# The last layer of a four-layer kernel, image by image instead of half by half

**Profile.** How to read it: one execution, slowest core, us unless ns; L and a number is a source line. 1 busy time by engine, 2 the same in 40 slices (tenths; PEclk the granted TensorE clock), 3 DMA queues, 4 the chain that set the end, 5 groups by cost and what they waited for, 6 DMA issues and landing times.

```text
span 227.5 us, 2747 instructions; the slowest of 8 cores (223.0 to 227.5 us)
## 1 busy us (share of the span) xinstructions
PE 201.3 (89%) x1020; PEld 118.7 (52%) x1020; DVE 163.2 (72%) x315; ACT 93.4 (41%) x154; POOL 13.6 (6%) x21
## 2 busy tenths in 40 slices
PE   0889997999799579899999899999998999899970
PEld 0615586476266369626567754488873342244420
DVE  2442565967957998795894925086983999999991
ACT  2127676144343945714239922002025074357320
POOL 8000000000000001003000000000000000000030
PEclk9999999999999965999999999999999999999997
DMA  6994000000000000000000000000000000220004
GB/s 123 281 281 163 0 1 0 3 1 0 0 3 0 0 0 3 0 0 3 0 1 0 3 0 0 0 3 0 0 0 0 0 0 0 50 46 0 0 19 177
DMA packets 3650, 6.61 MB, mean 29 GB/s; under 512 B 880, under 2 KB 1840, under 8 KB 3632
## 3 DMA queue, kind: packets, MB, share of 16 engines
q1 hardware_dynamic: 3632, 6.38, 9.7%
HBM read 4.80 MB, written 1.05 MB: 26 GB/s over the span
## 4 chain that ended last, share of the span: by engine, by line
PE 57%; DVE 25%; ACT 6%; issue 5%; DMA 3%; SPq 2%; POOL 0%; DVEq 0%; ACTq 0%
PE psO L642 13%; PE psN L784 9%; PE psN L972 5%; PE psO L607 5%; PE psN L607 4%; PE psN L764 3%; DMA pwT<-in_pwT 3%; DVE xc L1537 3%; PE psO L709 3%; DVE samp L1927 3%; DVE GQt L1825 2%; PE psM L619 2%; PE psM L590 2%; PE psN L728 2%; DVE GTs L1850 2%
## 5 line engine op out<-in xcount | busy, mean ns | idle before, releaser
L642 PE MATMUL psO<-samp,w 128*128 128x512 f32 x72 | 33.2, 600 | 0.0
L764 PE MATMUL psN<-GQt,xq 64*128 64x144 f32 x192 | 18.4, 332 | 3.7 <-DVE GQt L1825 2.2
L642 PEld LDWEIGHTS psO<-samp,w 128*128 128x128 f32 x72 | 12.8, 190 | 13.2 <-issue 12.3
L1291 ACT ACTIVATE samp<-psN,vec 128x512 f32<-128x512 f32 x20 | 13.8, 688 | 13.1 <-PE psN L972 13.1
L764 PEld LDWEIGHTS psN<-GQt,xq 64*128 64x128 f32 x192 | 15.4, 218 | 6.9 <-issue 4.4
L1071 ACT ACTIVATE samp<-psN 128x576 f32<-128x576 f32 x24 | 14.7, 648 | 5.2 <-PE psN L764 4.9
L1107 ACT ACTIVATE xn<-x,gst 128x1024 f32<-128x1024 f32 x4 | 5.0, 1252 | 21.7 <-DVE gst L1419 21.7
L562 POOL TENSOR_TENSOR gst<-gst,neg_half 128x1 f32<-128x1 f32 x8 | 4.8, 606 | 144.2 <-DVE gst L1399 144.2
L810 PE MATMUL psN<-img,w 128*128 128x512 f32 x28 | 13.1, 605 | 0.2 <-DVE img L1680 0.2
L1825 DVE STREAM_TRANSPOSE GQt<-GTs 128x576 f32<-128x576 f32 x16 | 12.2, 768 | 0.1
L1850 DVE TENSOR_TENSOR GTs<-hf 128x576 f32<-128x576 f32 x16 | 11.7, 735 | 0.1
(11 more groups left out here) (206 smaller groups left out, 388.4 us busy)
## 6 DMA issues: line engine op xcount, KB each, us to landing
w<-in_w SPq DMA_DIRECT2D x2, 576.0 KB, 8.1
out<-yout SPq DMA_DIRECT2D x4, 256.0 KB, 2.7
x2p<-in_r SPq DMA_DIRECT2D x1, 576.0 KB, 10.9
xin<-in_x SPq DMA_DIRECT2D x2, 256.0 KB, 3.2
xin<-in_x SPq DMA_DIRECT2D x1, 512.0 KB, 6.6
xin<-xc SPq DMA_DIRECT2D x2, 256.0 KB, 3.7
tab<-in_tab SPq DMA_DIRECT2D x1, 430.0 KB, 6.3
kh_w<-in_kh SPq DMA_DIRECT2D x1, 320.0 KB, 7.9
```

What stands on the lines that cost most here:

```text
L642: last = mm(dst[:, h, :], wgt[:, k, :], rhs(h, k), start=(k == 0), stop=(k == K9 - 1))
L764: last = mm(pair(s, u)[:, g, :].rearrange("p (k r c) -> p k r c", k=K9, c=SW)[:, :, :, cols], xQ[rows, t, a, e, :], w[rows, e, :, :, cols] ...
L1291: nc.scalar.activation(out, bank(m)[0:out.shape[0]], fn, **kw).then_inc(l3_act, 1)
```

**Starting point.**

| what | value |
| --- | --- |
| time, median of 3 runs | 230.62 us (230.16 to 231.42) |
| profiled execution: time, span of its slowest core | 229.24 us, 227.5 us |
| spans of the eight cores | 223.0 to 227.5 us |
| TensorE products busy | 201.3 us, 89% of the span |
| TensorE weight loads busy (they overlap the products) | 118.7 us, 52% |
| VectorE busy | 163.2 us, 72% |
| ScalarE busy | 93.4 us, 41% |
| mean granted TensorE clock of that core | 0.972 |

**Task.**

```python
h = _pw(x, proj_in_w, proj_in_b)                 # 1x1 convolution, 128 -> 128 channels
x1, x2 = h[:, :C2], h[:, C2:]                    # 64 channels each
x_conv = _pw(relu(_pw(x1, cb_w1, cb_b1)), cb_w2, cb_b2)
kh = tanh(_pw(_dw(x2, hk_dw_w, ..., 0, PAD), hk_pw_w, hk_pw_b))      # 7 taps along a row
attn_h = _fsa(x2, kh, HEADS, axis=3)             # five weighted taps, summed
kv = tanh(_pw(_dw(attn_h, vk_dw_w, ..., PAD, 0), vk_pw_w, vk_pw_b))  # 7 taps along a column
attn = _fsa(attn_h, kv, HEADS, axis=2)
s_sig = sigmoid(einsum('bc,bcn->bn', at.mean(-1), xc) / C2)[:, None, :]
spatial_map = s_sig * xc
c_sig = sigmoid(einsum('bcn,bn->bc', at, xc.mean(1)) / N)[:, :, None]
channel_map = c_sig * at
out = _pw(concatenate([spatial_map, channel_map], axis=1), proj_out_w, proj_out_b)
```

**Change tried.** A tile of the last layer now holds one image in 512 columns: partitions 0 to 63 are the 64 channels of its upper 16 rows, partitions 64 to 127 those of its lower 16 rows. The index that chose the half now chooses the image, so image 0 runs through each stage ahead of image 1.

- The input product and first taps of image 0 no longer wait for image 1's normalisation, whose steps stand between them on VectorE.
- The padded map `ahp` has six more rows for each image, and ScalarE copies the three rows at the seam of the upper and lower half (`halo`). The vertical taps wait for it.
- The sums over an image's pixels have their two halves in different partitions. A product of one column with `fold_halves` adds them and hands the result to all partitions.
- Gate, map and output of image 0 are put between the steps of image 1's last `sum_up`; those of image 1 come behind it.
- The swapping DMA, the copies of `at`, GpSimd's part of the map and the filler products `keep_warm` of the last layer go. One call of two filler products (`FILL`) stands between the output of image 0 and the gate of image 1.
- An output half is now two products of 64 partitions each, added up in PSUM, where it was one of 128.

The core of the diff:

```diff
+                def start_x2(s):
+                    d = product(P_X2 + s)
+                    for h in range(2):
+                        if s == 0:
+
+                            pe.wait_ge(xn_ready, since(xn_ready, nth("L3A")))
+                            pe.wait_ge(added2, since(added2, 3))
...
+                        last = mm(d[C2 * h:C2 * h + C2, :], win2T[:], img_rows(s, h), start=True, stop=True)
+                    last.then_inc(l3_product, 1)
+
+                def kernels(v, s):
+
+                    pe.wait_ge(l3_dw, since(l3_dw, 2 * v + s + 1))
+                    for t in KERNEL_ORDER:
+                        image_map(p_kern(v, s, t), s, (kh_w, kv_w)[v][:, t, :], dwo)
+
...
-                        last = mm(d[C2 * s:C2 * s + C2, :], win2T[:], img_rows(s, h), start=True, stop=True)
+                        pe.wait_ge(l3_halo, since(l3_halo, s + 1))
+                    for n in range(DW_PE[v][s]):
+                        last = mm(psO[0][:, s, :], diag[:, v, n, :], shifted(v, DW_FIRST + n, s),
+                                  start=(n == 0), stop=(n == DW_PE[v][s] - 1))
+                    last.then_inc(l3_centre, 1)
...
+                def gate(s):
+
+                    pe.wait_ge(l3_at, since(l3_at, s + 1))
+                    if s:
+
+                        pe.wait_ge(l3_wss, since(l3_wss, 1))
+                    mm(ps[0][:, 2:3], fold_halves, st3[:, 3 * s:3 * s + 1], start=True, stop=True).then_inc(l3_sum, 1)
+
+                    pe.wait_ge(l3_csum, since(l3_csum, s + 1))
+                    if s:
+
+                        pe.wait_ge(l3_csig, since(l3_csig, 1))
+                    mm(ps[1][:, 2:3], fold_halves, st3[:, 3 * s + 1:3 * s + 2], start=True, stop=True).then_inc(l3_csums, 1)
+
+                    pe.wait_ge(l3_wss, since(l3_wss, s + 1))
+                    image_map(P_GATE + s, s, wss[s], xc)
+
+                def output(s):
+                    if s:
+
+                        pe.wait_ge(l3_act, since(l3_act, P_MEAN + 1))
+
+                    pe.wait_ge(l3_scaled, since(l3_scaled, s + 1))
+                    for part, (weights, maps) in enumerate(((woS[s], at[:]), (woT[:, 0, :], sm))):
+                        if part:
+
+                            pe.wait_ge(l3_maps, since(l3_maps, s + 1))
+                        for h in range(2):
+                            own = slice(C2 * h, C2 * h + C2)
+                            last = mm(final[s][:, h, :], weights[own, :], maps[own, HALF * s:HALF * s + HALF],
+                                      start=(part == 0), stop=(part == 1))
+                            if part:
+                                last.then_inc(l3_out, 1)
+
+                start_x2(0)
+                group_mean("L3B")
+                middle_taps(0, 0)
+                start_x2(1)
+                middle_taps(0, 1)
+                kernels(0, 0)
+                kernels(0, 1)
+                middle_taps(1, 0)
+                for s in range(2):
+                    hidden(s)
+                kernels(1, 0)
+                for s in range(2):
+                    channels(s)
                 middle_taps(1, 1)
...
+                kernels(1, 1)
                 for s in range(2):
+                    image_map(P_MEAN + s, s, blk64, xc)
+                gate(0)
+                output(0)
+                keep_warm(psT[:, 0, :], FILL)
+                gate(1)
+                output(1)
...
+                def halo(s):
+                    a, b, first = slice(0, C2), slice(C2, C), ROWS * s
+
+                    act.wait_ge(l3_ah, since(l3_ah, s + 1))
+                    copy(ahp[a, first + 16 + LPAD:first + ROWS, :], ahp[b, first + LPAD:first + 2 * LPAD, :])
+                    copy(ahp[b, first:first + LPAD, :], ahp[a, first + 16:first + 16 + LPAD, :]).then_inc(l3_halo, 1)
+
+                def channel_gate(s):
+
+                    act.wait_ge(l3_csums, since(l3_csums, s + 1))
+                    nc.scalar.activation(st3[:, 3 * s + 2:3 * s + 3], ps[1][:, 2:3], ACT.Sigmoid).then_inc(l3_csig, 1)
...
+                padded_x2(0)
+                last_normalise()
+                padded_x2(1)
+                kernels(0, 0)
+                kernels(0, 1)
+                halo(0)
+                for s in range(2):
+                    image_maps(P_U, s, u3[0:C2], ACT.Relu, bias=bu[:])
+                kernels(1, 0)
+                halo(1)
+                for s in range(2):
+                    image_maps(P_XC, s, xc, ACT.Identity, bias=vec[:, V_BCB2:V_BCB2 + 1])
+                kernels(1, 1)
+                for s in range(2):
+                    image_maps(P_MEAN, s, xm, ACT.Copy)
+                for s in range(2):
+                    channel_gate(s)
+                    image_maps(P_GATE, s, sg, ACT.Sigmoid)
...
-                end_stats("L3B")
-                affine("L3B")
...
-                        dve.wait_ge(l3_ah, since(l3_ah, 1 if h == 0 and n == 0 else 2))
+
+                        dve.wait_ge(l3_halo, since(l3_halo, h + 1))
...
+                def channel_sum(s):
+
+                    dve.wait_ge(l3_at, since(l3_at, s + 1))
+                    dve.wait_ge(l3_act, since(l3_act, P_MEAN + s))
+                    v_.scalar_tensor_tensor(slot(tmp3, s), slot(at, s), 1.0, slot(xm, s), ALU.mult, ALU.mult,
+                                            accum_out=st3[:, 3 * s + 1:3 * s + 2]).then_inc(l3_csum, 1)
+
+                def gate_weights(s):
+
+                    dve.wait_ge(l3_sum, since(l3_sum, s + 1))
+                    v_.tensor_tensor(wss[s], blk64, ps[0][:, 2:3].broadcast_to((C, C)), ALU.mult).then_inc(l3_wss, 1)
+
+                def channel_weights(s):
+
+                    dve.wait_ge(l3_csig, since(l3_csig, s + 1))
+                    v_.tensor_scalar(woS[s], woT[:, 1, :], st3[:, 3 * s + 2:3 * s + 3], None, ALU.mult)\
+                        .then_inc(l3_scaled, 1)
+
+                def spatial_map(s):
+
+                    dve.wait_ge(l3_act, since(l3_act, P_GATE + s))
+                    v_.tensor_tensor(slot(sm, s), slot(sg, s), slot(xc, s), ALU.mult).then_inc(l3_maps, 1)
+
+                end_stats("L3B")
                 depthwise3(0, 0, 0)
+                affine_var("L3B")
                 depthwise3(0, 0, 1)
+                affine_scale("L3B")
+                depthwise3(0, 0, 2)
+                pair_sum(0, 0)
+                depthwise3(0, 0, 3)
+                join(0, 0)
                 depthwise3(0, 1, 0)
-                depthwise3(0, 0, 2)
                 depthwise3(0, 1, 1)
-                depthwise3(0, 0, 3)
                 depthwise3(0, 1, 2)
-                join(0, 0)
                 depthwise3(0, 1, 3)
-                pair_sum(0, 0)
                 depthwise3(0, 1, 4)
-                pair_sum(0, 1)
                 join(0, 1)
                 ahead = sum_up(0, 0, weigh(0, 0, 1), {2: lambda: weigh(0, 1, 1)})
-                sum_up(0, 1, ahead, {0: lambda: depthwise3(1, 0, 0), 2: lambda: depthwise3(1, 0, 1)})
-                depthwise3(1, 0, 2)
-                depthwise3(1, 1, 0)
-                depthwise3(1, 0, 3)
-                depthwise3(1, 1, 1)
+                pair_sum(0, 1)
+                for n in range(4):
+                    depthwise3(1, 0, n)
+                join(1, 0)
+                sum_up(0, 1, ahead, {})
                 pair_sum(1, 0)
-                join(1, 0)
+                for n in range(5):
+                    depthwise3(1, 1, n)
                 join(1, 1)
                 ahead = sum_up(1, 0, weigh(1, 0, 1), {2: lambda: weigh(1, 1, 1)})
-                sum_up(1, 1, ahead, {2: first_weights})
...
+                pair_sum(1, 1)
+                sum_up(1, 1, ahead, {0: lambda: channel_sum(0), 1: lambda: gate_weights(0),
+                                     3: lambda: channel_weights(0), 2: lambda: spatial_map(0)})
+                channel_sum(1)
+                gate_weights(1)
+                store_ready(0, 0)
+                channel_weights(1)
+                store_ready(0, 1)
+                spatial_map(1)
                 for h in range(2):
+                    store_ready(1, h)
...
-    tab[:, T_SWAP:T_SWAP + C] = (p[:, None] // C2 != p[None, :] // C2) / (C2 * N)
+    tab[:, T_FOLD:T_FOLD + C] = (p[:, None] % C2 == p[None, :] % C2) / N
```

More of the change, by code:

```diff
@@ L48 @@
 LW = W + 2 * LPAD
+ROWS = 16 + 2 * LPAD
 POOL = 9
@@ L69 @@
 T_DUP = T_ORG + 4 * TILES
-T_SWAP = T_DUP + PAIRS * C
-TAB_N = T_SWAP + C
+T_FOLD = T_DUP + PAIRS * C
+TAB_N = T_FOLD + C
 T_NORM = T_BLK
@@ L82 @@
 WU_AT = 440
+FILL = 2
 FIRST_ROUND = {name: count for count, names in (
[L86 to L89, removed]
+    (1, "conv_copied signs_ready upper_ready w2_ready"),
+    (2, "distances_ready doubled_ready dw0_ready l3_ah l3_at l3_csig l3_csum l3_csums l3_halo l3_maps "
+        "l3_scaled l3_sum l3_wss om2_ready pads_zero pooled_ready prep strip8_ready unmasked_ready "
+        "unsigned_ready w0_ready weights_ready wide_ready"),
```

(125 more changed lines are left out.)

65 lines of the change are left out of this document (16 added, 49 removed).

**Predicted.** It took VectorE to bound the last layer. Its terms, -3.5 - 2.4 + 1.6 + 2.8 + 1.6 + 0.3 = +0.4 us, went with a forecast of 231.0 us, range 227.3 to 235.2 us.

**Effect.** Slower: a run takes 0.84% more time than it did.

The changed kernel takes 231.95 us (median of 11 runs, 230.34 to 233.43), the kernel before on the same chip 230.13 us: ratio 1.0084, 95% interval 1.0053 to 1.0116. It is slower by 1.8 us. Ratios are taken over undisturbed executions alone, so a ratio can differ a little from the quotient of two medians.

The account below looks back on a forecast made before the run.

Parts of the forecast that it names:

- The likeliest case: Whole kernel: 231.0 us, from terms summing to +0.4 us; within 0.5% of before had chance 0.27.
- the larger chance (0.40) on slower: Whole kernel: slower by over 0.5% had chance 0.40, faster by over 0.5% had 0.33.
- VectorE bounds the layer: Last layer: VectorE sets the time, with no gap worth naming from 175.28 us to the last attention sum.
- The two waits for the copies: Halo copies on ScalarE behind five tanh: VectorE stalls 1.3 us for image 0 and 1.5 us for image 1, +2.8 us.
- The wait for image 1's fold: After the last sum: two filler products of 0.88 us stand in front of image 1's fold, +1.6 us.
- The part behind the last attention sum: Tail of 8.9 us before: only image 1's gating and four residuals stay, 6.5 us, so -2.4 us; fold wait +1.6 us.
- the part in front of that sum: Up to the last attention sum: early start -3.5, image 0's gating +1.6, halo copies +2.8, unmixed sums +0.3 us.
- the early start: First gap: about 4.0 us of image 0's work under image 1's normalisation, second image about 0.5 us later, so -3.5 us.
- the waits inside sums and taps that are no longer mixed: VectorE in the last layer: waits inside the unmixed sums add 0.3 us.
- image 0's gating in front of the last sum: VectorE in the last layer: image 0's gating now stands in front of the last attention sum, +1.6 us net.
- the way to 235 us: TensorE: fillers, gate and output products at half clock would take about 4 us more, giving 235 us; no separate chance.

**Why the prediction was right in its range and wrong in its sum.**

The main cause of the measured outcome, 231.95 us against 230.13 us, is waiting of VectorE, the engine that bounds the last layer, at two kinds of hand-over that the order by image creates. It waits 0.93 us (image 0) and 1.25 us (image 1) for the copies that hand each half of an image the three rows at the seam from its other half; they stand in ScalarE's queue behind the fifth tanh of the other image. And it waits 1.90 us for the fold of image 1, the one-column product that adds the sums of the two halves; it stands on TensorE behind image 0's last output product and two filler products. With the copies moved ahead of that tanh, these fillers taken away and TensorE's clock held by four fillers elsewhere, the kernel took 226.69 us, 1.0% less than before; with the clock held alone it took 231.05 us, 0.45% more. VectorE's time for the layer was 51.60 and 55.03 us in these two, and 53.05 us before.

The second cause is TensorE's clock: on six of the eight cores it fell to about half behind 2 to 3 us in which TensorE was busy at most 0.7 us; on the two others the same waits left it at full. That made the layer 55.84 us in the mean where full clock gives 55.03 us, mostly by a longer wait for the fold: 2.38 us in the mean, 3.33 us on core 7.

The likeliest case was put at 231.0 us, about no change, in a range of 227.3 to 235.2 us, with the larger chance (0.40) on slower. The time lies in the range and on that side. That it lies only 1 us off is partly luck: 1.5 us too little in front of the last sum and 0.8 us for the clock were missing, and 0.9 us that the kernel gained at its very end was not in the sum either. Point by point:

- "VectorE bounds the layer" was right. With four more filler products in TensorE's own waits the layer took 55.03 us, as it did on the cores that kept the clock without them, and of 3.5 us of wait taken from VectorE the layer gave back 3.43 us.
- The two waits for the copies were foreseen with their mechanism and counted as 1.3 and 1.5 us; they measured 0.93 and 1.25 us. With the copies left out, so that the seam rows stay zero, the kernel took 230.0 us, ratio 1.0008; with the copies only one place earlier in the queue, 230.17 us, ratio 1.0020.
- The wait for image 1's fold was foreseen as 1.6 us and measured 1.90 us at full clock. Taking the fillers away alone gave 1.0 us and not 1.6 us, because image 0's output product in front of the fold ran partly at half clock then and left 0.6 to 1.5 us of wait.
- The part behind the last attention sum was foreseen as 8.9 - 2.4 + 1.6 = 8.1 us and measured 8.11 us at full clock. Here misses cancel: the part took 8.81 us before and not 8.9 us (the sum ends at 213.46 + 0.68 us, the last residual at 222.95 us), and what is left of it without the wait for the fold is 6.2 us and not 6.5 us, while that wait is 0.3 us longer.
- The step that failed is the part in front of that sum: foreseen were -3.5 + 1.6 + 2.8 + 0.3 = +1.2 us, measured at full clock 46.93 - 44.24 = +2.69 us. Two terms were mis-sized to the fast side. The second image was to start 0.5 us later than the first tap did before (5.4 us behind the last statistics); it started 1.3 us later, at 6.66 us, so the early start gave about 4.0 - 1.3 = 2.7 us and not 3.5 us. And the waits inside sums and taps that are no longer mixed were put at 0.3 us: the fourteen taps that add to a running sum alone took 10.85 us from start to start, waits for other engines taken out, where they took 9.55 us. A tap of the same image needs the result of the tap just before it, and most taps of the two halves had alternated; that this is the reason fits the rows, but no run isolates it. The two other terms came out smaller than foreseen: the copies at 2.2 and not 2.8 us, and image 0's gating in front of the last sum at 1.4 and not 1.6 us net. With another 0.5 us in first taps, pair sums and joins the rows add up: -2.7 + 1.4 + 2.2 + 1.3 + 0.5 = +2.7 us.
- With the early start undone, but image 0 still ahead of image 1, the kernel took 235.73 us, 3.9 us more by the ratios. So that gain was real and was not lost later; measured against the kernel before, it was smaller than the new costs.
- The clock was named as the way to 235 us, at about 4 us; it came, but cost 0.8 us in the mean and at most 1.7 us. VectorE waits for TensorE in few of the stretches that ran at half clock. One stretch at half clock on three cores, image 1's vertical weight maps behind a 2.5 us wait for VectorE's join, was not foreseen at all.
- Not in the sum: the time from the last residual to the end of the span fell from 4.73 to 3.79 us in the mean of the cores. That image 0's stores are out of the way by then would explain it; no run isolates that.

With these sizes the sum is +1.99 (the layer at full clock) + 0.80 (clock) - 0.94 (end) = +1.85 us, and the times differ by 1.82 us; the end term is a mean over cores that differed by 2 us before, so agreement this close is partly luck.

The output halves, each now two products of 64 partitions, had no term in the sum. That held: two such products on different partitions took 1.13 us together, and one product of 128 partitions 1.12 us. The Trainium skill, "TensorEngine Tiling (Array Packing)", section "Key Properties", says that different tiles of the array can run their products in parallel; the trace agrees.

**What to carry to other kernels.**

When work that ran mixed is put in sequence, follow each hand-over on the engine that bounds the stage: what stands in front of the producer in its own queue, and does the bounding engine have work that doesn't depend on the last result meanwhile. A copy or a small product that the bounding engine waits for belongs one place ahead in its queue, and fillers that hold TensorE's clock belong into its own waits, not in front of a product that somebody waits for. Here moving the copies, taking two fillers away and putting four into TensorE's own waits turned +0.8% into -1.0%.

**What was not expected of the hardware.**

GpSimd's single operation in image 1's normalisation, 128x1 elements, takes 0.55 us on every core before and 0.99 us on every core in the changed kernel. Its row before on core 6, after on core 3, and on core 6 of the kernel with the early start undone, where VectorE does the whole normalisation before image 0's taps:

```profile
171.55 0.55 POOL L562 TENSOR_TENSOR gst<-gst,neg_half 128x1 f32<-128x1 f32 x1 [5.86 <-DVE gst L1399]
```

```profile
170.41 0.99 POOL L557 TENSOR_TENSOR gst<-gst,neg_half 128x1 f32<-128x1 f32 x1 [6.15 <-DVE gst L1430]
```

```profile
171.20 0.55 POOL L557 TENSOR_TENSOR gst<-gst,neg_half 128x1 f32<-128x1 f32 x1 [5.86 <-DVE gst L1433]
```

In the changed kernel a tap that reads two tiles in SBUF runs on VectorE as it starts (170.24 to 170.98 us). The 0.44 us delay image 1's normalisation, and with it the second image's start. The Trainium skill, "SBUF — State Buffer", section "🔬 SBUF: two separate sides", says that VectorE and GpSimd share a pair of ports, which an instruction of VectorE with two SBUF inputs holds against a reading GpSimd until it is done. The traces agree: 0.99 us beside the tap, and 0.55 us on every core without one, before and with the taps put behind the normalisation. That run changed more than this, so what the 0.44 us cost in time stays an estimate from these rows.
